# Self-attention scores in fp32 groups of 32 rows, and the cross-attention keys' trip through DRAM started among them, in a two-layer attention kernel

## The chip, the cores and the metric

The kernel runs on the 8 cores of one Trainium2 chip. Each core computes one of eight batch elements and shares nothing with the others. The metric is the device time of the slowest core in microseconds; what is shown of a trace is core 1, the slowest of the profiled execution.

## The reference

x is (8, 256, 128), the context (8, 512, 128); there are 16 heads of 8 columns. Three attentions follow each other, which the kernel calls A, B and C, with a feed-forward net between B and C.

```
# A: self-attention, causal, window 64, with a slope per head
mask = (j <= i) & (i - j < 64);  bias = slopes[h] * (j - i)
s = where(mask, q @ k.T / sqrt(8) + bias, -1e9)
x = layernorm(x + softmax(s) @ v @ swo + sbo)
# B: cross-attention on the context, no mask
x = layernorm(x + mha(q=x, k=mem, v=mem))
x = layernorm(x + gelu(x @ w1 + b1) @ w2 + b2)
# C: cross-attention of another layer, both sides RMS-normed, key mask
out = rmsnorm(x + mha(q=rmsnorm(x), k=rmsnorm(mem), v=rmsnorm(mem)) @ Wo)
```

## The kernel before

**Order.** `ORDER` (L61) is a list of steps written out by hand, such as `SA0.1@12`: step S (scores) of stage A, query tile 0, part 1, in PSUM banks 1 and 2; `+2` adds two idle products ahead of it, which keep TensorE busy (`keep_warm`, L348). Every engine walks the same list and does its share of each step, in that order. A step waits for the semaphores of what it reads and for its banks to be emptied. Queries go in two tiles (t = 0, 1) of 128 rows. XT and CT transpose x and the context, Q, K and V are the projections, X the score products whose maxima VectorE takes, M brings the negated maxima into the query operand, S the score products in transposed form that ScalarE exponentiates, P the product with the values, R, D, W and O division and output projection, N the norm; T, U, F, G and Y are the feed-forward net, BO the biases, CN the norms of the context.

**Operands.** fp32 queries and keys are split into three bf16 parts. Six pairs of parts (`PAIRS`) of the 8 columns of a head are stacked in 48 rows, with 16 more rows for maxima, slopes or mask, so that one bf16 product over 64 rows (half of the array) gives fp32 scores. Eight heads share each half (`LOCAL`). The stacked queries `qst` are made by QS: products of `qs` with selecting matrices `sel` (12 of 128x128 a step, L530), evacuated by ScalarE (L632). `sel` is made by VectorE, eight multiplications of a loaded pattern (L677). The keys of A are stacked in the same way, by KS: 24 products with `sel_k`, a loaded constant of 768 KB, and 8 with the slopes in `own` (L516, L518), evacuated by VectorE (L820). The keys of B and C are stacked by DRAM: ScalarE and GpSimd split them (L615, L622, L914 to L918), SP stores the parts in `k_parts_B` (L304) and gathers them into `kst` in four transfers (L311).

**Stage A before.** The maxima (L361, L390) are 64x64 tiles, in two steps a tile: band mask products, then 16 products with stacked operands. VectorE writes `negmax`, GpSimd splits it in three (L884 to L889), M transposes the parts (L542), and ScalarE or VectorE adds them to `qst` (L642, L818). Then S (L423) has 16 products of 64 rows by 128 columns with 64 moving columns, and ScalarE takes exponentials of 128x1024 (L635). KB stands behind the first S step of A, MA's four steps ahead of it or close by.

**Loads.** SP issues x, `ident`, `early` (the A weights and columns), `marks` (identity, bands, the selecting pattern), `sel_k`, `own`, the context `cin`, `cross` (weights of B and C), then the constant rows of `kst` for B; later the stacking of B's keys, `feed`, and the same for C. GpSimd issues `rows` (vectors) and the mask. The order on SP is the order above.

Of the kernel before, what the change touches and what calls it, by code (L numbers as in the profile page):

```python
# [7 lines left out]
ALU = mybir.AluOpType  # L8
# [9 lines left out]
DH = D // H  # L18
P = 128
# [18 lines left out]
HALF = P // 2  # L38
LOCAL = H // 2
ROW_M, ROW_1, ROW_X = 0, 3, HALF - DH * NG  # L40
QUADS = H // 4
# [20 lines left out]
XTA@1 KA@3+2 QA@6 VA@2 KSA.1@4 KSA.0@2 QSA1.0@0 QSA0.1@3 QSA0.0@6 CN KSA.2@4 KSA.3@1 XA0.0@02 XA0.1@34 QSA1.1@0  # L62
xA1.0@12 xA1.1@56 mA0.0@0 CTB@1 MA0.1@4 MA1.0@3 SA0.0@56 MA1.1@4 KB@0 SA0.1@12 PA0.0 PA0.1 SA1.0@56 PA0.2 PA0.3
RA0 SA1.1@12 DA0@0 BO@4 PA1.0 PA1.1 WA0@0 CTC@6+1 OA0@2 PA1.2 NA0 PA1.3 RA1 VC@4+1 DA1@2+1 XTB0@5 QB0@0+1 WA1@4
OA1@1+3 NA1 QSB0.0@6 QSB0.1@4+1 xB0.0@12 XTB1@0 xB0.1@56 VB@4 XB0.3@10 xB0.2@23 QB1@4 xB0.4@56+1 mB0.0@1
SB0.1@01 QSB1.0@4+1 XB0.7@23 SB0.0@01 xB0.5@56 mB0.1@4 QSB1.1@2 xB1.0@01 SB0.3@34 XB0.6@25 mB0.2@6+2 SB0.2@01
# [3 lines left out]
DB1@5+1 XTC0@3 QC0@6 WB1@1 OB1@5+1 QSC0.0@2 NB1 QSC0.1@1 XC0.0@34 TB1@2 XC0.1@56+1 xC0.3@01 UB1@4 XC0.4@23+4  # L70
mC0.0@4 FB1@5 SC0.1@01 GB1 XC0.2@24+2 YB1 xC0.5@56 SC0.0@01+1 XC0.6@23+1 XTC1@0 QC1@1+2 PC0.0 MC0.1@5 XC0.7@60
mC0.2@1 QSC1.0@4 QSC1.1@5 SC0.5@23 XC1.1@61 SC0.3@45 XC1.0@06 SC0.2@23 XC1.3@01 SC0.4@45 XC1.5@23 mC0.3@6 PC0.1
# [23 lines left out]
BY_ACT = ("XT", "CT", "Q", "K", "V", "QS", "S", "W", "T", "U")  # L96
BY_DVE = ("X", "M", "D", "O", "F", "BO", "KS")


def splits(step):  # L100

    return step.name == "Q" or (step.name == "K" and step.stage == "A")


def by_act(step):
    return step.name in BY_ACT or (step.name == "M" and step.other)


class Plan:
# [3 lines left out]
    def __init__(self, order):  # L113
# [3 lines left out]
        for s in self.steps:  # L117
            if s.name == "X":
                made = [(s.key + (g,), s.banks[g:g + 1]) for g in range(2)]
            else:  # L120
                made = [(s.key, s.banks)] if s.banks else []
            for key, mine in made:
                numbers = self.act_at if by_act(s) else self.dve_at
# [21 lines left out]
def score_step(stage, slot):  # L145

    return slot // 4 if stage == "A" else slot


def max_step(stage, slot):  # L150
    return slot // 4 if stage == "A" else slot // 2


def one_batch(nc, a, out, plan):
# [3 lines left out]
    with ExitStack() as ctx:  # L158
# [13 lines left out]
        kst = [sb(f"kst{i}", [P, LOCAL, LK], BF16) for i in range(3)]  # L172
# [28 lines left out]
        ident, early, marks = sb("ident", [P, P]), sb("early", [P, 3 * P + 13 + LOCAL]), sb("marks", [P, 6 * P], BF16)  # L201
        cross, feed = sb("cross", [P, 9 * P]), sb("feed", [P, 2 * FF])
        cols, slot_cols = early[:, 3 * P:3 * P + 13], early[:, 3 * P + 13:]
        w_self = early[:, 0:3 * P].rearrange("p (i n) -> p i n", n=P)
        identb, band, first_band = (marks[:, i * P:(i + 1) * P] for i in range(3))
        sel_slot = marks[:, 3 * P:].rearrange("p (i n) -> p i n", n=P)
        sel, sel_k = (sb(name, [P, LOCAL, 3, P], BF16) for name in ("sel", "sel_k"))
        own = sb("own", [2 * ROW_X, P + LOCAL * LQ], BF16)
        own_rows, own_extra = own[:, 0:P], own[:, P:].rearrange("p (l k) -> p l k", k=LQ)
# [11 lines left out]
        q_col, k_col = {"A": cols[:, 0:1], "B": cols[:, 2:3]}, {"A": cols[:, 1:2], "B": cols[:, 3:4]}  # L221
        gq_col, gc_col, b1_cols, bv_cols = cols[:, 4:5], cols[:, 5:6], cols[:, 6:10], cols[:, 10:12]
        one_rows = cols[:, 12:13]
        w_of = {"A": [w_self[:, i, :] for i in range(3)], "B": [w_cross[:, i, :] for i in range(3)],
# [6 lines left out]
        early_loaded, marks_loaded = sem("early_loaded"), sem("marks_loaded")  # L231
# [33 lines left out]
        def banks_of(key):  # L265
            mine = plan.banks[key]
            return ps[:, mine[0], :] if len(mine) == 1 else ps[:, mine[0]:mine[0] + 2, :]

        def split_of(step, src):

            if step.name == "K":
# [778 lines left out]
```

## Time and profile before

| | us |
|---|---|
| median of 3 runs (127.8 to 129.83) | 128.0 |
| span of the profiled execution, slowest core | 128.1 |
| spans of the 8 cores | 125.1 to 128.1 |
| TensorE, VectorE, ScalarE, GpSimd busy | 99.8, 81.3, 70.8, 43.5 |
| SP's issues of `early`, `marks`, `sel_k`, `cin`, `cross` start at | 1.7, 2.2, 2.7, 3.6, 4.1 |

The span of the profiled execution is the time from the first to the last instruction of its slowest core, and stands within 0.1 us of the median. Busy TensorE time counts overlapping products once and includes the idle products. The page cuts the span in 40 slices of 3.2 us. "Chain" means the chain of work that ended last, followed back from the last instruction to what released each step.

### The profile page before, as it was taken

The numbers are of one execution on the slowest core, as the hardware profiler recorded it, in microseconds if no ns is written. First come the engines' busy times: TensorE is split into PE (matmuls) and PEld (weight loads), VectorE is DVE, ScalarE is ACT, GpSimd is POOL, SyncE is SP. The second block draws the span as 40 slices with busy tenths as digits, with TensorE's granted clock in tenths as the row PEclk, the third lists the DMA queues.
The fourth block names the chain that finished last, engine by engine and source line by source line (L and its number), as shares of the span: only waits on it lengthen the run. The fifth ranks groups of instructions, "written<-read, shape, count | busy, mean of one in ns | idle before, by whom it ended". The sixth has DMA issues, their size and how long they took to land.

```text
span 128.1 us, 3719 instructions; the slowest of 8 cores (125.1 to 128.1 us)
## 1 busy us (share of the span) xinstructions
PE 99.8 (78%) x1502; PEld 63.4 (49%) x1502; DVE 81.3 (63%) x199; ACT 70.8 (55%) x117; POOL 43.5 (34%) x133
## 2 busy tenths in 40 slices
PE   0582999788797549798889799877878968889950
PEld 0271395565683416363555458644543835557620
DVE  4099353992295516989899530567969989953052
ACT  4140033268734402398666999635694597699510
POOL 8990024362632302203423166303315233360011
PEclk9998569999999965799999999999999999999999
DMA  3899710001418850000000033640000000000001
GB/s 64 173 265 227 256 43 5 0 0 51 160 47 183 181 132 8 3 0 0 5 0 5 0 123 128 150 101 0 0 0 3 5 0 5 0 0 5 5 0 41
DMA packets 5648, 7.61 MB, mean 59 GB/s; under 512 B 528, under 2 KB 5024, under 8 KB 5568
## 3 DMA queue, kind: packets, MB, share of 16 engines
q1 hardware_dynamic: 5456, 6.72, 19.8%
q0 software_dynamic: 176, 0.66, 2.3%
q8 instruction: 12, 0.20, 0.6%
q14 instruction: 4, 0.03, 0.1%
HBM read 5.66 MB, written 1.70 MB: 57 GB/s over the span
## 4 chain that ended last, share of the span: by engine, by line
PE 29%; DVE 28%; ACT 16%; DMA 12%; issue 5%; POOL 5%; SPq 2%; POOLq 1%; DVEq 0%
DVE negmax L715 19%; ACT probs L635 10%; DMA kst<-k_parts_B 6%; PE pv L454 5%; PE ps L530 4%; PE ps L398 4%; DMA marks<-in_c_marks_dram 4%; PE ps L516 4%; DVE sel L677 3%; DMA k_parts_B<-ks 3%; PE ps L518 2%; PE ps L351 2%; PE ps L542 2%; PE ps L507 2%; POOL rs L895 1%
## 5 line engine op out<-in xcount | busy, mean ns | idle before, releaser
L715 DVE TENSOR_REDUCE negmax<-ps 128x1 f32<-128x512 f32 (+3 forms) x62 | 44.0, 768 | 6.3 <-PE ps L398 6.0
L635 ACT ACTIVATE probs<-ps 128x1024 f32<-128x1024 f32 x36 | 35.1, 1032 | 5.8 <-PE ps L430 4.4
L454 PE MATMUL pv<-probs,vp 128*32 128x128 f32 (+1 forms) x640 | 20.0, 265 | 1.2 <-ACT probs L635 1.0
L398 PE MATMUL ps<-kst,qst 64*128 64x512 bf16 x64 | 12.9, 415 | 6.1 <-DMA kst<-k_parts_B 3.2
L454 PEld LDWEIGHTS pv<-probs,vp 128*32 128x32 f32 x640 | 15.1, 109 | 4.3 <-ACT probs L635 2.1
L632 ACT ACTIVATE qst<-ps,early 128x512 bf16<-128x512 f32 x12 | 8.1, 687 | 15.5 <-PE ps L530 15.4
L895 POOL TENSOR_TENSOR rs<-ms,minushalf 128x1 f32<-128x1 f32 x10 | 5.8, 581 | 29.0 <-DVE ms L769 17.7
L351 PE MATMUL ps<-idle 128*128 128x512 bf16 x36 | 12.6, 403 | 1.6 <-DVE negmax L715 0.8
L430 PE MATMUL ps<-qst,kst 64*128 64x128 bf16 x256 | 11.5, 217 | 1.2 <-ACT qst L642 0.9
L642 ACT CAST qst<-ps 3x256 bf16<-3x256 f32 (+1 forms) x18 | 6.9, 384 | 6.5 <-PE ps L542 6.4
L530 PE MATMUL ps<-qs,sel 128*128 128x128 bf16 x144 | 10.4, 232 | 0.1
L430 PEld LDWEIGHTS ps<-qst,kst 64*128 64x128 bf16 x256 | 7.6, 94 | 5.6 <-ACT qst L642 1.7
L884 POOL CAST mparts<-negmax 128x4 bf16<-128x4 f32 (+1 forms) x12 | 2.5, 207 | 22.6 <-DVE negmax L715 19.0
L530 PEld LDWEIGHTS ps<-qs,sel 128*128 128x128 bf16 x144 | 9.3, 105 | 1.0 <-issue 0.5
L398 PEld LDWEIGHTS ps<-kst,qst 64*128 64x128 bf16 x64 | 3.0, 94 | 12.0 <-issue 6.2
L751 DVE TENSOR_SCALAR den<-ps 128x16 f32<-128x16 f32 x6 | 1.0, 173 | 10.9 <-PE ps L547 10.9
L516 PE MATMUL ps<-ks,sel_k 128*128 128x256 bf16 x24 | 5.2, 342 | 2.8 <-DVE ks L744 2.8
L542 PE MATMUL ps<-marks,mparts 128*128 128x128 bf16 x48 | 6.1, 222 | 1.7 <-POOL mparts L889 0.9
L818 DVE TENSOR_TENSOR qst<-ps,qst 128x256 bf16<-128x256 f32 (+1 forms) x11 | 5.3, 490 | 3.0 <-PE ps L542 3.0
L820 DVE CAST kst<-ps 128x512 bf16<-128x512 f32 x4 | 2.8, 692 | 5.6 <-PE ps L518 5.6
L542 PEld LDWEIGHTS ps<-marks,mparts 128*128 128x128 bf16 x48 | 2.9, 97 | 5.8 <-issue 2.2
L351 PEld LDWEIGHTS ps<-idle 128*128 128x128 bf16 x36 | 3.5, 105 | 4.1 <-ACT probs L635 1.2
(128 smaller groups left out, 151.7 us busy)
## 6 DMA issues: line engine op xcount, KB each, us to landing
sel_k<-in_c_sel_k_dram SPq DMA_DIRECT2D x1, 768.0 KB, 8.0
kst<-k_parts_B SPq DMA_DIRECT2D x4, 192.0 KB, 3.8
kst<-k_parts_C SPq DMA_DIRECT2D x4, 192.0 KB, 4.1
rows<-in_vectors_dram POOLq DMA_DIRECT2D x1, 640.0 KB, 12.3
cross<-in_cross_dram SPq DMA_DIRECT2D x1, 576.0 KB, 13.6
feed<-in_feed_dram SPq DMA_DIRECT2D x1, 512.0 KB, 8.2
k_parts_B<-ks SPq DMA_DIRECT2D x1, 384.0 KB, 3.6
k_parts_C<-ks SPq DMA_DIRECT2D x1, 384.0 KB, 2.6
```

The costliest lines, as they stand in the source:

```text
L351: nc.tensor.matmul(dst.rearrange("p (a b) -> p a b", b=P), idle[:, :], idle[:, :].rearrange("p (o b) -> p o b", o=1).to_broadcast([P, 4, P ...
L398: nc.tensor.matmul(both[g], q[half_rows(g), n, :], k[half_rows(g), n, :], start=True, stop=True).then_inc(dve_filled, 1)
L430: mm = nc.tensor.matmul(dst[:, g, c * P:(c + 1) * P], k[half_rows(g), n, c * P:(c + 1) * P], q[half_rows(g), n, :], start=(c == 0), stop=( ...
L454: mm = nc.tensor.matmul(pv[32 * j:32 * j + 32, t, dst:dst + n], vp[i][:, 2 * t + c if s == "A" else c, 4 * quad + j, :], probs[t][:, src:s ...
L516: nc.tensor.matmul(to, sel_k[:, 2 * n + j, part, :], ks[:, part, 0:LQ], start=(j == 0 and part == 0), stop=False, skip_group_check=True)
L530: mm = nc.tensor.matmul(dst[:, j * P:(j + 1) * P], sel[:, 4 * n + j, part, :], qs[:, t, part, :], start=(j == 0 and part == 0), stop=(j == ...
L542: mm = nc.tensor.matmul(dst[:, j * P:(j + 1) * P], mparts[t][:, n * slots + j, :], identb, start=(j == 0), stop=(j == slots - 1), skip_gro ...
L632: ins = nc.scalar.activation(qst[t][:, 4 * n:4 * n + 4, :], src.rearrange("p (l q) -> p l q", q=P), ACT.Identity, bias=one_rows)
L635: ins = nc.scalar.activation(probs[t][:, n * 1024:(n + 1) * 1024].rearrange("p (g n) -> p g n", g=2), src, ACT.Exp, scale=SCALE)
L642: ins = nc.scalar.copy(qst[t][mine, n * slots:(n + 1) * slots, :], src[mine, 0:slots * P].rearrange("p (l q) -> p l q", q=P))
L715: return nc.vector.tensor_reduce(dst, src, AX.X, ALU.max, negate=True)
L895: nc.gpsimd.tensor_tensor(rs[:, t:t + 1], ms[:, t:t + 1], minushalf[:, 0:1], ALU.pow).then_inc(power_done[t], 1)
```

## The change

Stage A's scores no longer use stacked bf16 parts. Four heads' keys or queries lie in four groups of 32 rows: two heads' 16 key columns, a row for the maximum and two for the slopes. Queries lie in the same rows with the other head's rows set to zero. Scores are fp32 products over one group of 32 rows. Two weight matrices each for keys and queries (`KA.0`, `KA.1`, `QA.0`, `QA.1`) give these layouts directly, the slopes by an fp32 product of one row. ScalarE evacuates the first of each, VectorE the second. KS and QSA are gone, with `sel_k`, `own`, the pattern and the multiplications. Maxima of A are written in fp32 into `m_own`; M is one step a tile, four fp32 transposes, added by VectorE; GpSimd splits nothing in A.

CTB and KB stand between the first and the second tile's maxima of A, ahead of xA1. So the keys of B are split and sent to DRAM while A's scores are computed.

In B and C the heads are numbered otherwise, `sel` is loaded (384 KB, the half for each half of the rows), and QS becomes one step a tile: 24 products of 64 rows, alternating between the halves of the array, into two banks, both evacuated by ScalarE. The loads are in another order, with `ident`, `slopes` and `cols` on ScalarE's queue, and the values' weights (`early_v`) by themselves. XTA has seven idle products ahead of it.

```diff
-XTA@1 KA@3+2 QA@6 VA@2 KSA.1@4 KSA.0@2 QSA1.0@0 QSA0.1@3 QSA0.0@6 CN KSA.2@4 KSA.3@1 XA0.0@02 XA0.1@34 QSA1.1@0
-xA1.0@12 xA1.1@56 mA0.0@0 CTB@1 MA0.1@4 MA1.0@3 SA0.0@56 MA1.1@4 KB@0 SA0.1@12 PA0.0 PA0.1 SA1.0@56 PA0.2 PA0.3
+XTA@1+7 KA.0@3 KA.1@4 QA.0@5 QA.1@6 VA@2 CN XA0.0@01 XA0.1@34 CTB@5 KB@2 xA1.0@01 xA1.1@34 MA0@6
+MA1@2 SA0.0@01 SA0.1@34 PA0.0 PA0.1 SA1.0@56 PA0.2 PA0.3
-OA1@1+3 NA1 QSB0.0@6 QSB0.1@4+1 xB0.0@12 XTB1@0 xB0.1@56 VB@4 XB0.3@10 xB0.2@23 QB1@4 xB0.4@56+1 mB0.0@1
-SB0.1@01 QSB1.0@4+1 XB0.7@23 SB0.0@01 xB0.5@56 mB0.1@4 QSB1.1@2 xB1.0@01 SB0.3@34 XB0.6@25 mB0.2@6+2 SB0.2@01
+OA1@1+3 NA1 QSB0@46 xB0.0@12 XTB1@0 xB0.1@56 VB@4 XB0.3@10 xB0.2@23 QB1@4 xB0.4@56+1 mB0.0@1
+SB0.1@01 QSB1@42 XB0.7@23 SB0.0@01 xB0.5@56 mB0.1@4 xB1.0@01 SB0.3@34 XB0.6@25 mB0.2@6+2 SB0.2@01
...
+        k_own, q_own = sb("k_own", [P, 2, PAD + LQ]), sb("q_own", [P, 2, 2, LQ])
+        m_own = [sb(f"m_own{t}", [P, 4, P]) for t in range(QT)]
...
             sp.dma_start(x[0][:, :, :], a["x"].rearrange("(t p) d -> p t d", p=P)).then_inc(x_loaded, 16)
-            sp.dma_start(ident[:, :], a["c_ident"]).then_inc(ident_loaded, 16)
             sp.dma_start(early[:, :], a["early"]).then_inc(early_loaded, 16)
             sp.dma_start(marks[:, :], a["c_marks"]).then_inc(marks_loaded, 16)
-            sp.dma_start(sel_k[:, :, :, :].rearrange("p l i n -> p (l i n)"), a["c_sel_k"]).then_inc(sel_k_loaded, 16)
-            sp.dma_start(own[:, :], a["c_own"]).then_inc(own_loaded, 16)
             sp.dma_start(cin[:, :, :], a["ctx"].rearrange("(t p) d -> p t d", p=P)).then_inc(ctx_loaded, 16)
+            sp.dma_start(early_v[:, :], a["early_v"]).then_inc(early_v_loaded, 16)
             sp.dma_start(cross[:, :], a["cross"]).then_inc(cross_loaded, 16)
+            sp.dma_start(sel[:, :, :, :].rearrange("p j i n -> p (j i n)"), a["c_sel"]).then_inc(sel_loaded, 16)
...
+        def group_rows(g, n):
+            return slice(HALF * g + GROUP * n, HALF * g + GROUP * (n + 1))
...
                                 mm = nc.tensor.matmul(both[g][BLK * half:BLK * half + BLK, j * P:(j + 1) * P],
-                                                      q[half_rows(g), 4 * n + j, half * BLK:half * BLK + BLK],
-                                                      k[half_rows(g), 4 * n + j, key:key + 2 * BLK],
+                                                      q_own[rows_of, j // 2, j % 2, query:query + BLK],
+                                                      k_own[rows_of, j // 2, key:key + 2 * BLK],
                                                       start=False, stop=(j == 3), skip_group_check=True)
...
                                 mm = nc.tensor.matmul(dst[:, g, at:at + BLK],
-                                                      k[half_rows(g), first + j, key:key + 2 * BLK],
-                                                      q[half_rows(g), first + j, c * BLK:c * BLK + BLK],
+                                                      k_own[rows_of, j // 2, key:key + 2 * BLK],
+                                                      q_own[rows_of, j // 2, j % 2, query:query + BLK],
                                                       start=False, stop=(j == 3 and c == 1), skip_group_check=True)
...
+                elif name == "K" and s == "A":
+                    pe.wait_ge(slopes_loaded, 16)
+                    nc.tensor.matmul(dst[:, 0:LQ], slopes[:, n * P:(n + 1) * P], slopes[:, 2 * P:], start=True,
+                                     stop=False)
+                    pe.wait_ge(early_loaded, 16)
+                    pe.wait_ge(act_emptied, ACT_AT["XT", "A", None, 0] + 1)
+                    mm = nc.tensor.matmul(dst[:, 0:LQ], w_own[:, n, :], x_pad[:, PAD:], start=False, stop=True)
...
+                elif name == "M" and s == "A":
+
+                    pe.wait_ge(dve_emptied, max(DVE_AT["X", "A", t, i, 1] for i in range(2)) + 1)
+                    pe.wait_ge(ident_loaded, 16)
+                    for j in range(4):
+                        mm = nc.tensor.transpose(dst[:, j * P:(j + 1) * P], m_own[t][:, j, :], ident[:, :])
...
+            def stack_queries(step):
+
+                _, s, t, _ = step.key
+                both = [empty_banks(step.key + (half,)) for half in range(2)]
+                keep_warm(both[0], step.warm)
+                pe.wait_ge(sel_loaded, 16)
+                made = 2 * SPLIT_AT["Q", s, t, 0]
+                pe.wait_ge(split_steps, made + 1)
+                for part in range(3):
+                    if part == 2:
+                        pe.wait_ge(split_steps, made + 2)
+                    for j in range(4):
+                        for half in range(2):
+                            mm = nc.tensor.matmul(both[half][:, j * P:(j + 1) * P], sel[half_rows(half), j, part, :],
+                                                  qs[half_rows(half), t, part, :], start=(j == 0 and part == 0),
+                                                  stop=(j == 3 and part == 2), skip_group_check=True)
+                            if j == 3 and part == 2:
+                                mm.then_inc(act_filled if by_act(step, step.key + (half,)) else dve_filled, 1)
...
         def _(act):
+            act.dma_start(ident[:, :], a["c_ident"]).then_inc(ident_loaded, 16)
+            act.dma_start(slopes[:, :], a["c_slopes"]).then_inc(slopes_loaded, 16)
+            act.dma_start(cols[:, :], a["cols"]).then_inc(cols_loaded, 16)
...
-            def selections():
-
-                dve.wait_ge(marks_loaded, 16)
-                for slot in range(LOCAL):
-                    nc.vector.tensor_scalar(sel[:, slot, :, :], sel_slot, slot_cols[:, slot:slot + 1], None, ALU.mult
-                                            ).then_inc(sel_set, 1)
...
+                if step.name == "K":
+                    return nc.vector.tensor_scalar(k_own[:, 1, PAD:], src[:, 0:LQ], k_own_col[:, 1:2], None, ALU.add)
+                for i in range(2):
+                    ins = nc.vector.tensor_scalar(q_own[:, 1, i, :], src[:, 0:LQ], q_mask[:, i:i + 1],
+                                                  q_own_col[:, 2 + i:3 + i], ALU.mult, ALU.add)
```

## Rows read from the trace of the kernel before

**Rows 1.** Page: busy tenths of VectorE and ScalarE in 40 slices of 3.2 us.

```profile
DVE  4099353992295516989899530567969989953052
ACT  4140033268734402398666999635694597699510
```

**Rows 2.** Chain that ended last, core 1: start us, length us, what.

```profile
2.19 4.89 DMA marks<-in_c_marks_dram
7.10 3.62 DVE sel L677 x8
...
12.05 0.80 PE ps L516 x3
...
16.39 3.10 PE ps L530 x36
...
39.18 7.31 DMA kst<-k_parts_B
```

**Rows 3.** Timeline around B's start: start us, length us, engine, line, operation.

```profile
42.65 0.69 ACT L632 ACTIVATE qst<-ps,early 128x512 bf16<-128x512 f32 x1 [1.50 <-PE ps L530]
...
43.77 0.35 DVE L783 SCALAR_TENSOR_TENSOR x<-z,rs,rows 128x128 f32<-128x128 f32 x1 [0.51 <-POOL rs L895]
...
46.74 0.61 PE L398 MATMUL ps<-kst,qst 64*128 64x512 bf16 x2 [3.24 <-DMA kst<-k_parts_B]
...
47.46 2.36 DVE L715 TENSOR_REDUCE negmax<-ps 128x2 f32<-128x1024 f32 x2 [3.33 <-PE ps L398]
...
48.22 2.08 PE L507 MATMUL ps<-cross,ctxTB 128*128 128x128 f32 x8
```

**Rows 4.** Timeline of stage A, same columns.

```profile
6.25 1.22 PE L501 MATMUL ps<-x_pad,early 128*128 128x256 f32 x2 [0.27 <-DMA early<-in_early_dram]
...
7.26 1.06 PE L498 MATMUL ps<-x_pad,early 128*128 128x256 f32 x2
...
8.12 1.09 PE L507 MATMUL ps<-early,x_pad 128*128 128x128 f32 x8
...
22.13 0.39 PE L390 MATMUL ps<-kst,qst 64*64 64x128 bf16 x16
22.60 4.82 DVE L715 TENSOR_REDUCE negmax<-ps 128x4 f32<-128x512 f32 x6
...
26.34 0.66 PE L485 MATMUL ps<-ident,cin 128*128 128x128 f32 x4 [0.16 <-DVE negmax L715]
...
28.03 0.40 PE L423 MATMUL ps<-qst,kst 64*128 64x64 bf16 x16
...
28.85 1.08 PE L501 MATMUL ps<-ctxTB,cross 128*128 128x512 f32 x2
...
32.20 0.65 PE L454 MATMUL pv<-probs,vp 128*32 128x64 f32 x32 [0.57 <-ACT probs L635]
...
34.05 0.44 PE L547 MATMUL ps<-ident,raw 128*128 128x128 f32 x2
```

**Rows 5.** DMA issues of the span: KB each, us from issue to landing.

```profile
sel_k<-in_c_sel_k_dram SPq DMA_DIRECT2D x1, 768.0 KB, 8.0
...
cross<-in_cross_dram SPq DMA_DIRECT2D x1, 576.0 KB, 13.6
...
cin<-in_ctx_dram SPq DMA_DIRECT2D x1, 256.0 KB, 12.7
...
early<-in_early_dram SPq DMA_DIRECT2D x1, 202.5 KB, 4.5
marks<-in_c_marks_dram SPq DMA_DIRECT2D x1, 192.0 KB, 4.9
```

**Rows 6.** Groups by line and shape: count, busy us, mean ns, idle before.

```profile
L390 PE MATMUL ps<-kst,qst 64*64 64x128 bf16 x64 | 1.6, 216 | 0.0
```

**Rows 7.** Two stretches: busy us (count) by engine, granted clock, DMA share, GB/s.

```profile
12.00:22.60 10.60, 10.47 (x88) 6.09 (x88) 4.80 (x15) 2.04 (x3) 2.08 (x2) 0.70 0.35 115
46.60:52.00 5.40, 5.26 (x20) 2.86 (x20) 3.49 (x4) 0.91 (x3) 0.78 (x4) 0.50 0.08 23
```

## What the change does to the time, predicted from the rows

> **What bounds the kernel now.** I read the page's slices and chain first, to see which stretch is empty; then the chain of waits in order of time, to see what the start hangs on; then the timelines of core 1, the slowest, for durations; last the stretches, for the clock. The reader is to see this. From about 50 us on either VectorE or ScalarE is nearly always busy, and the work there is maxima and exponentials, which this change leaves alone. Up to 46.7 us both have long holes [rows 1]. The chain runs through a constant's arrival (7.1 us), eight multiplications that make `sel`, KS products, 36 QS products in one piece, later KB, and the cross keys' trip to DRAM and back, which ends at 46.5 [rows 2]. The last wait before B is that DMA. The other operand of B's first product, `qst`, was ready long before: ScalarE's first copy for tile 0 ends at 43.34, and the norm of tile 1 ends at 44.1 [rows 3]. So two paths meet at 46.7: the keys by DRAM, last by 3.2 us, and self-attention with its norm. Both hang on the first 29 us.
>
> **What the change takes out of the start.** It takes the 768 KB `sel_k` and the `own` load, the eight `sel` multiplications (3.62 us), the splits of both A operands on VectorE, 32 KS products with 4 evacuations, 48 QS products with 4 evacuations, and GpSimd's splits for the four MA steps. From VA's end (9.2) to the first maximum (22.60) the kernel before does nothing else for the maxima [rows 2, 4]. KB moves from behind the first SA step to between the halves of A's maxima, so that the DRAM trip starts early.
>
> **The new start, step by step.** (1) `early` landed at 6.2 us [rows 4]. It is issued half a microsecond sooner, since `ident` moves to ScalarE's queue, but has 260 KB and not 202.5 [rows 5]. I keep 6.2. (2) Five products of 256 columns (KA.0's slope product lies ahead of the wait), two instructions each. Before, QA's two fill the time from 7.26 to VA's start at 8.12, 0.43 us each, and VA's eight, half as wide, take 1.09, under 0.12 apart when the last one's latency is taken off [rows 4]: a 256-column instruction costs 0.43 slow and 0.22 fast. Seven idle products at the head now keep TensorE busy from about 1 to 4 us, so I take the fast rate: 10 x 0.22 = 2.2, giving 8.4; slow it is 10.5. (3) VA waits for `early_v`, which is behind `ctx` on SP. `marks`, with 586 KB up to its end, landed at 7.1, `sel_k` with 1354 KB at 10.7 (issue at 2.7 plus 8.0); 868 KB would be 8.4 by that line. But `ctx` itself came only at 16.3 [rows 5], later than the line gives, so I take 9.8 (bounds 7.1 and 16.3). VA takes 1.0: 10.8. VectorE does its share of K and Q and the four `ctx` squares beside this; maxima queue behind those squares and are not later than TensorE, if `ctx` is there by 10. (4) One XA step. Before, 16 products of 128 columns in 64x64 tiles took 0.39 us, 0.22 of it the last one's latency [rows 4, 6]: a pace of about 0.012, a quarter of what 128 columns take on the full array, so four tiles run at once. An fp32 product costs four times the columns; P's fp32 products, 32 instructions of 64 columns in 0.65 [rows 4], run four at once too. So 64 x 0.0133 = 0.85, and with 0.25 for band products and hand-over 1.1. Alone each would make it 3.6. Two steps: 13.0. (5) CTB 0.66, its copy 0.69 as ScalarE's of that size, KB 1.0 [rows 3, 4]: 15.3. `cross` must have landed at 14.3; it came at 17.7 behind 1.75 MB [rows 5], now some 0.8 MB is ahead of it on SP, and I estimate 12.8. (6) Two more XA steps, 2.2: 17.5. VectorE follows with the last two of its maxima, whose six cost 4.82 before [rows 4] and cost the same, 1.2 each: 16.4 + 2.4 = 18.8. (7) MA0's four fp32 transposes lie beside the maxima; one addition of 128x512, about 0.69, follows: 19.5. MA1's addition lies beside S, and GpSimd's chain between the two is gone. (8) Four SA steps. Before, 16 products of 64 columns took 0.40 in two row halves at once [rows 4]. By streaming alone four times that pace is 0.85, 1.1 with the band. But the stationary side is now 32 fp32 loads of 128 columns. Where such loads are seen (VA), they keep pace with products 0.116 apart; 32 of them in two row groups would be 1.85. I take 1.5, between 1.1 and 1.9, as neither row settles it; 3.7 if the groups don't overlap at all. Between the steps lie two P pairs of 0.5: 19.5 + 6.0 + 1.0 = 26.5 for DA0, which was at 34.05 [rows 4].
>
> The Trainium skill, page "TensorE: Matmul & The Clock Gate", section "LDWEIGHTS (loading the stationary operand)", has a load cost its columns over 1.2 GHz, 107 ns for 128 columns, however few rows it has. By that page each SA step would be an estimated 1.7 us in two row groups, 0.8 us more than my sum in total; no row here has a 32-row fp32 load to compare.
>
> So self-attention's tail is 7.5 us earlier. From DA0 to NA1 nothing is changed; QSB's 24 products now run in row halves, two at once, so both halves of `qst` are ready when the first was. NA1 frees VectorE at 44.1 - 7.5 = 36.6, and `qst` is ready at 43.34 - 7.5 = 35.8.
>
> **The K side.** From KB's start to the last gather's landing were 46.5 - 28.85 = 17.65 us [rows 2, 4]. The gathers keep their pieces (48 rows, 1 KB), the stores are unchanged, and `feed` and the constants for C still follow them on SP. KB at 14.3 gives 31.95, some 4 us before it is needed. So the wait for the DMA goes, and last next is self-attention's norm and its queries: 4 us of the early keys are not paid out.
>
> **The sum.** B's first maximum starts at 36.6 instead of 47.46 [rows 3]: 10.85. From 46.60 to 52.00 TensorE ran at a granted clock of 0.50, 1.2 GHz, after 3.2 us without work: it was busy 5.26 of 5.40 us, VB took 2.08 against VA's 1.09, and VectorE worked 3.49 [rows 3, 4, 7]. Of its 1.91 us of hole 0.86 lie before the first maximum and are counted; the other 1.05 goes with the low clock. The later QS steps save TensorE about half of 24 x 0.086 us each [rows 2], 3 us for three; where VectorE and ScalarE are the bound it is worth nothing, so between 0 and 3 I take 0.4. The rest, some 79 us, I leave: its order, maxima, exponentials and transfers are the same and shift together. 128.1 - 10.85 - 1.05 - 0.4 = 115.8 for the profiled execution; the median of the runs shown is 0.1 lower, so 115.7.
>
> **Rivals.** *TensorE's fp32 steps are dearer.* The loads don't overlap (SA 1.9) and XA costs up to 2.0, or the clock is low for part of the start: 12.00 to 22.60 ran at 0.70 on average after a hole from 9.2 to 12.05 [rows 4, 7], and the new start has two holes of about 1.4. SA at 1.9 adds 1.6, XA at 2.0 adds up to 3.6: 117.3 to 120.9. Against it: the new holes are half as long, and the pace of tiled products in the rows is that of overlap.
>
> *The constants land late.* If `cross` is as late as before, 17.7, KB stands in TensorE's order ahead of the other two XA steps: 3.4 us, 119.1. For it: `rows`, 640 KB on GpSimd's queue, shares the engines. Against: 0.5 MB less is moved.
>
> *The start is shorter.* `early_v` at 8.4 and SA at 1.1 give 1.4 + 1.6: 112.7.
>
> *The head start isn't kept.* The keys turn last again, by over 4 us of slip in the gathers, or B's middle, where another engine binds, takes the time back: with 10 of the 12.3 us lost, 125.7. Against it: after 50 us the slices show compute that waits for nothing of the start.
>
> *Slower than before.* The 32-row fp32 tiles do not overlap: XA 3.6 and SA 3.7, 4 x 2.5 + 4 x 2.2 = 18.8 more, 134.5. It decides from 12.3 us more, 1.5 for each of the eight steps. Against it: every tiled product in the trace overlaps.
>
> **Numbers.** Forecast case (113.5 to 117.2) 0.55; fp32 steps dearer 0.20; constants late 0.08; shorter 0.09; not kept 0.04; slower 0.04. The likeliest is 115.7. The range goes from below the short case to the dear one, 111.5 to 121.0; the last two cases and the edges are left out. About 2% is what a measurement here can tell from no change. Faster, below 125.4: 0.92; within 2%: 0.04; slower: 0.04.
>
> **What would show it.** A's first maximum at about 12 us (22.6 before); XA 1.1 and SA 1.5 a step; KB's start at 14 to 15; the last gather landed before 33; B's first maximum at 36 to 37, with NA1 or `qst` and not a DMA as the last before it; VB in 1.05 at full granted clock; from there to the end about 79 us. I am wrong if TensorE's clock shows 0.50 in the first 20 us, if XA0.0 waits beyond 11 us for `early_v`, or if a DMA is the last wait before B.

## The result, and the profile after

| | before | after |
|---|---|---|
| median of 4 executions, us | 128.4 (127.8 to 129.83) | 137.6 (135.23 to 143.78) |
| span of the profiled execution, slowest core | 128.1 | 133.6 (its time: 135.58) |
| spans of the 8 cores | 125.1 to 128.1 | 131.2 to 133.6 |
| granted clock of the cores, mean | 0.945 to 0.979 | 0.884 to 0.922 |

The kernel became slower: the ratio is 1.053, with a 95% interval of 1.043 to 1.063. It leaves out the two executions of after above 136 us, in which one to three single cores took 137.8 to 142.0 us at a clock of 0.82 to 0.85; why single cores do that is a question of its own, which the second half of the experiments takes up. The forecast was 115.7 us.

The page of after, core 6, in slices of 3.3 us: TensorE, VectorE, ScalarE and the granted clock [rows 1 has VectorE and ScalarE of before].

```profile
PE   7869887999999986757988899976995868889860
...
DVE  4062629100005557969889840356978969973042
ACT  3331140023213344467656999925785387699610
...
PEclk9955999655555899997799999999999999999999
```

The hole of VectorE has moved and grown: it is nearly empty from 24 to 40 us. TensorE is not. It has a 9 in each of those slices, and in the same slices the granted clock stands at half, or just above it in the first. The timeline of stage A on core 6, TensorE alone (start us, length us, line, operation, tile; L399 is XA, L441 SA, L474 P, L554 DA0; [rows 4] has the same steps of before):

```profile
10.13 2.07 PE L536 MATMUL ps<-early_v,x_pad 128*128 128x128 f32 x8 [1.27 <-DMA early_v<-in_early_v_dram]
...
14.63 1.10 PE L399 MATMUL ps<-k_own,q_own 32*64 32x128 f32 x32
...
17.08 1.10 PE L530 MATMUL ps<-ctxTB,cross 128*128 128x512 f32 x2 [0.77 <-ACT ctxTB L632]
...
23.41 3.07 PE L441 MATMUL ps<-q_own,k_own 32*128 32x64 f32 x32
26.41 0.61 PE L432 MATMUL ps<-marks 64*128 64x256 bf16 x4
26.95 3.67 PE L441 MATMUL ps<-q_own,k_own 32*128 32x64 f32 x32
30.55 1.08 PE L474 MATMUL pv<-probs,vp 128*32 128x64 f32 x32
...
37.27 3.68 PE L441 MATMUL ps<-q_own,k_own 32*128 32x64 f32 x32
40.87 0.69 PE L554 MATMUL ps<-ident,raw 128*128 128x128 f32 x2
```

An SA step took 0.40 us before and takes up to 3.68 now. Two stretches of the same core (columns as in [rows 7]) show that this is work and not waiting, all of it at the lower of the clock's two levels:

```profile
28.00:32.00 4.00, 4.00 (x62) 3.41 (x60) 0.00 (x0) 1.02 (x1) 0.00 (x0) 0.50 0.92 226
...
36.00:40.00 4.00, 4.00 (x62) 3.42 (x55) 0.00 (x0) 1.23 (x2) 0.00 (x0) 0.50 0.00 0
```

The weight loads alone (second busy figure) fill 3.4 of 4 us. What the clock adds is seen on core 0, where the first SA step still ran at the full clock:

```profile
22.95 2.00 PE L441 MATMUL ps<-q_own,k_own 32*128 32x64 f32 x32
24.88 0.39 PE L432 MATMUL ps<-marks 64*128 64x256 bf16 x4
25.20 3.07 PE L441 MATMUL ps<-q_own,k_own 32*128 32x64 f32 x32
```

So the cost has two factors: 2.00 us a step at the full clock, and 1.84 times that at the lower level. On every core TensorE stands empty for 0.93 us ahead of MA1, before the clock falls; on core 7 it falls within MA1, on the other seven inside the SA steps.

The start of B on core 6, in the same view, answers to [rows 3]:

```profile
51.59 0.39 PE L417 MATMUL ps<-kstB,qst 64*128 64x512 bf16 x2 [0.74 <-ACT qst L694]
51.99 0.35 DVE L839 SCALAR_TENSOR_TENSOR x<-z,rs,rows 128x128 f32<-128x128 f32 x1 [0.51 <-POOL rs L961]
52.26 4.72 DVE L765 TENSOR_REDUCE negmax<-ps 128x2 f32<-128x1024 f32 x5
...
53.04 1.16 PE L536 MATMUL ps<-cross,ctxTB 128*128 128x128 f32 x8
```

The wait for the DMA is gone, VectorE comes from NA1 straight to the maxima, and VB takes 1.16 us instead of 2.08, all as forecast. Only it starts at 52.26 us and not at 36.6 (47.46 before). From there to the end are 81.3 us; before they were 80.6. VB's gain went into a new wait in B's middle: `QSB1@42` fills bank 2, which XB0.7 needs next, so XB0.7 waits for both of ScalarE's copies, and VectorE stands behind it:

```profile
59.63 0.39 PE L417 MATMUL ps<-kstB,qst 64*128 64x512 bf16 x2 [1.14 <-ACT qst L694]
60.06 4.75 DVE L765 TENSOR_REDUCE negmax<-ps 128x1 f32<-128x512 f32 x6 [1.10 <-PE ps L417]
```

```profile
59.63 0.39 PE L417 MATMUL ps<-kstB,qst 64*128 64x512 bf16 x2 [1.14 <-ACT qst L694]
...
60.06 4.75 DVE L765 TENSOR_REDUCE negmax<-ps 128x1 f32<-128x512 f32 x6 [1.10 <-PE ps L417]
```

### The profile page after: what moved, and what is told of

It is laid out like the page before. It is cut to its first block, busy times and chain, and to the rows that moved or that the text cites. A ratio compares the mean times of both kernels' runs of the same rounds, so it can differ in the third digit from the quotient of the medians.

```text
span 133.6 us, 3791 instructions; the slowest of 8 cores (131.2 to 133.6 us)
## 1 busy us (share of the span) xinstructions
PE 108.6 (81%) x1553; PEld 72.0 (54%) x1553; DVE 75.4 (56%) x183; ACT 67.3 (50%) x112; POOL 40.7 (30%) x119
## 4 chain that ended last, share of the span: by engine, by line
PE 40%; DVE 24%; ACT 20%; issue 6%; DMA 4%; POOL 2%; ACTq 1%; POOLq 0%; DVEq 0%
DVE negmax L765 15%; PE ps L441 11%; ACT probs L668 11%; PE pv L474 7%; DMA cols<-in_cols_dram 4%; PE ps L399 3%; PE ps L417 3%; POOL rs L961 2%; PE ps L361 2%; ACT hT L683 2%; PE ps L432 2%; PE ps L448 2%; DVE bvb L726 2%; PE ps L542 1%; PE ps L549 1%
## 5 line engine op out<-in xcount | busy, mean ns | idle before, releaser
L765 DVE TENSOR_REDUCE negmax<-ps 128x1 f32<-128x512 f32 (+1 forms) x56 | 39.2, 760 | 3.7 <-PE ps L417 3.3
L474 PE MATMUL pv<-probs,vp 128*32 128x128 f32 (+1 forms) x640 | 21.0, 279 | 0.9 <-ACT probs L668 0.9
L474 PEld LDWEIGHTS pv<-probs,vp 128*32 128x32 f32 x640 | 16.1, 118 | 4.1 <-ACT probs L668 1.7
L441 PEld LDWEIGHTS ps<-q_own,k_own 32*128 32x128 f32 x128 | 14.0, 325 | 1.6 <-issue 1.6
L441 PE MATMUL ps<-q_own,k_own 32*128 32x64 f32 x128 | 14.7, 419 | 0.0
L417 PE MATMUL ps<-kstB,qst 64*128 64x512 bf16 x32 | 6.5, 420 | 3.0 <-ACT qst L694 1.9
L417 PE MATMUL ps<-kstC,qst 64*128 64x512 bf16 x32 | 5.9, 383 | 3.3 <-ACT qst L696 1.5
L674 ACT CAST qst<-ps 3x256 bf16<-3x256 f32 x16 | 5.8, 361 | 5.3 <-PE ps L549 5.2
L448 PE MATMUL ps<-qst,kstB 64*128 64x128 bf16 x128 | 6.2, 228 | 1.2 <-DVE negmax L765 0.9
L765 DVE TENSOR_REDUCE m_own<-ps 128x4 f32<-128x512 f32 (+1 forms) x6 | 5.0, 867 | 3.4 <-PE ps L399 3.2
L448 PE MATMUL ps<-qst,kstC 64*128 64x128 bf16 x128 | 5.7, 217 | 0.2
L916 POOL MEMSET vp<- 128x2048 f32 x3 | 5.4, 1807 | 0.3 <-POOLq L1122 0.3
```

Source lines behind the costliest of these rows:

```text
L417: nc.tensor.matmul(both[g], qst[t][half_rows(g), n, :], kst[s][half_rows(g), n, :], start=True, stop=True).then_inc(dve_filled, 1)
L441: mm = nc.tensor.matmul(dst[:, g, at:at + BLK], k_own[rows_of, j // 2, key:key + 2 * BLK], q_own[rows_of, j // 2, j % 2, query:query + BLK ...
L448: mm = nc.tensor.matmul(dst[:, g, c * P:(c + 1) * P], kst[s][half_rows(g), n, c * P:(c + 1) * P], qst[t][half_rows(g), n, :], start=(c == ...
L474: mm = nc.tensor.matmul(pv[32 * j:32 * j + 32, t, dst:dst + n], vp[i][:, 2 * t + c if s == "A" else c, 4 * quad + j, :], probs[t][:, src:s ...
L674: ins = nc.scalar.copy(qst[t][mine, n * 2:(n + 1) * 2, :], src[mine, 0:2 * P].rearrange("p (l q) -> p l q", q=P))
L765: return nc.vector.tensor_reduce(dst, src, AX.X, ALU.max, negate=True)
```

## Experiments

Twelve runs were made, of eleven kernels. The theory after the result: an SA step is set by its 32 loads of 128 fp32 columns, which run one after another although they lie in different row groups, and the granted clock falls on top. The rival: the 32-row products themselves don't overlap in streaming.

### Half the loads, the same columns

A stationary block of keys serves two heads, so 16 loads do the work of 32, and each product streams 128 columns instead of 64.

```diff
-                    for j in range(4):
+                    for i in range(2):
...
-                                mm = nc.tensor.matmul(dst[:, g, at:at + BLK],
-                                                      k_own[rows_of, j // 2, key:key + 2 * BLK],
-                                                      q_own[rows_of, j // 2, j % 2, query:query + BLK],
+                                to = dst[:, g, :].rearrange("p (j c q) -> p c j q", c=2, q=BLK)[:, c, 2 * i:2 * i + 2, :]
+                                mm = nc.tensor.matmul(to, k_own[rows_of, i, key:key + 2 * BLK],
+                                                      q_own[rows_of, i, :, query:query + BLK],
```

> SA of A with one stationary block of keys for the two heads that share it: 16 instead of 32 load instructions a step, and products of 128 moving columns instead of 64, so that the columns streamed are the same. Loads theory (SA is paced by fp32 loads of 128 columns, one after another, 0.057 us each at the full clock and 0.113 at half): a step falls from 2.0 (full) and 3.6 (half) to about 1.0 and 1.9, the four give back 7 to 9 us, span 125 to 127. Streams theory (the products of the two 32-row groups run one after another): same columns, so 3.6 a step stays, 133 to 134. Clock theory (the step is slow because the clock fell for a reason of its own): steps of about 1.9, span 127 to 129.

Core 1, timeline of stage A:

```profile
23.29 1.16 PE L442 MATMUL ps<-q_own,k_own 32*128 32x128 f32 x16
...
28.70 1.16 PE L442 MATMUL ps<-q_own,k_own 32*128 32x128 f32 x16
...
29.79 0.44 PE L554 MATMUL ps<-ident,raw 128*128 128x128 f32 x2
```

The streamed columns are the same, the loads half: 2.00 became 1.16 at the full clock, so (2.00 - 1.16) / 16 = 0.053 us a load. The rival would have left 2.00. All eight cores of this execution have 1.16 in all four steps and a granted clock of 1.00 there. On core 1 DA0 came at 29.79 instead of 40.87, B's first maximum at 39.78, and the profiled execution took 124.48 us (after: 135.58; before on the same chip: 129.01). But of five executions three took 135.2 to 136.5, with one to three single cores at 126.7 to 134.7 while the others stayed at 117 to 123, so the median is 135.16, still above before.

### The same products in bf16

```diff
-        k_own, q_own = sb("k_own", [P, 2, PAD + LQ]), sb("q_own", [P, 2, 2, LQ])
+        k_own, q_own = sb("k_own", [P, 2, PAD + LQ], BF16), sb("q_own", [P, 2, 2, LQ], BF16)
```

> The keys and queries of A as bf16 in the same 32-row groups: leaves out the low parts of A's operands, nothing else. Loads theory: bf16 loads of 128 columns were 22 ns apart before, so SA is 0.4 to 0.6 us and the clock stays full; span about 122. If the 32-row groups themselves were the cost, whatever the type, SA stays well above 1 us. For XA both say about 0.4, and VectorE's 0.69 to 1.2 a step then hides it, gain there at most 2 us.

One execution, 123.87 us. It leaves out the low parts of A's keys and queries. The tiles are as many and as small as in after, but each product is one pass instead of two, with a bf16 load. Core 6:

```profile
24.43 0.61 PE L441 MATMUL ps<-q_own,k_own 32*128 32x64 bf16 x16
...
28.57 0.41 PE L441 MATMUL ps<-q_own,k_own 32*128 32x64 bf16 x16
```

At the full clock a step is 0.41, as the stacked bf16 step of before [rows 4]; 0.61 is the same step at the lower clock. So groups of 32 rows cost nothing by themselves; fp32 in them does. The expectation that the clock stays full missed: on five of the eight cores at least one SA step ran at the lower level.

### The clock held up

Three idle products ahead of each SA step of after; the 32 loads stay.

```diff
-MA1@2 SA0.0@01 SA0.1@34 PA0.0 PA0.1 SA1.0@56 PA0.2 PA0.3
-RA0 SA1.1@12 DA0@0 ...
+MA1@2 SA0.0@01+3 SA0.1@34+3 PA0.0 PA0.1 SA1.0@56+3 PA0.2 PA0.3
+RA0 SA1.1@12+3 DA0@0 ...
```

> Three idle products of 512 columns on the whole array ahead of each of the four SA steps (0.65 us each at full clock, 1.3 at half). Clock theory, if full-array products hold the clock up: SA 2.0 instead of 3.6 in all four, 4.8 gained for 2.6 spent, span 131 to 132. Loads theory says only that a step can't fall under 2.0; if the clock falls all the same, the products cost 1.3 each and the span is 137 to 138.

131.02 us median (130.53 to 136.57), 1.013 of before (1.006 to 1.021): better than after, no better than before. On core 5, the slowest:

```profile
30.48 2.00 PE L441 MATMUL ps<-q_own,k_own 32*128 32x64 f32 x32
33.00 0.82 PE L361 MATMUL ps<-idle 128*128 128x512 bf16 x3
34.08 2.00 PE L441 MATMUL ps<-q_own,k_own 32*128 32x64 f32 x32
36.01 0.44 PE L554 MATMUL ps<-ident,raw 128*128 128x128 f32 x2
```

All four steps take 2.00 at a clock of 1.00, although the pause of 0.93 us ahead of MA1 is there as in after. From the first idle product (22.81) to DA0 are 13.2 us, and each three idle products take 0.75 of it, so 10.2 without them. In after, from M's end to DA0, it was 17.8 on core 6 (23.09 to 40.87) and 17.3 on core 3 (20.69 to 38.01): the low clock cost 7.1 to 7.6. With shared blocks it is 29.79 - 22.96 = 6.8, so the other half of the loads costs 3.4, which is 4 x 0.84.

### Early keys, in the kernel before

The order of before, with CTB and KB moved between the halves of A's maxima, and nothing else of the change.

```diff
-XA0.0@02 XA0.1@34 QSA1.1@0
-xA1.0@12 xA1.1@56 mA0.0@0 CTB@1 MA0.1@4 MA1.0@3 SA0.0@56 MA1.1@4 KB@0 SA0.1@12
+XA0.0@02 XA0.1@34 CTB@5 KB@6 QSA1.1@0
+xA1.0@12 xA1.1@56 mA0.0@0 MA0.1@4 MA1.0@3 SA0.0@56 MA1.1@4 SA0.1@12
```

> The kernel before with CTB and KB alone moved, to between the first two X steps of A and the second two: the part of the change that starts the DRAM trip early, by itself. The keys were last by 3.2 us before; with KB some 4 us earlier (24 to 25 instead of 28.85) the wait goes and the norm of A is last: B's first maximum at 45 to 46 instead of 47.5 and no low clock there, span 124.5 to 126.5. If the time is lost in A (KB stands before the second X steps, 2.3 us of TensorE), it comes out at 127 to 129.

It became slower, 132.32 us (131.7 to 132.72), ratio 1.023 (1.014 to 1.031). Both expectations missed. The DMA wait ahead of B is gone, but B's first maximum starts at 51.88 us on core 1 (47.46 before). One cause is GpSimd's queue:

```profile
27.70 1.15 POOL L914 TENSOR_TENSOR kr<-kr,ks 128x512 f32<-128x512 f32 x1 [7.65 <-ACT kr L622]
...
30.70 0.22 POOL L884 CAST mparts<-negmax 128x8 bf16<-128x8 f32 x1
...
31.78 0.58 PE L542 MATMUL ps<-marks,mparts 128*128 128x128 bf16 x4 [2.81 <-issue]
...
35.16 1.02 ACT L635 ACTIVATE probs<-ps 128x1024 f32<-128x1024 f32 x1 [1.59 <-PE ps L423]
```

The keys' split stands ahead of the splits of A's maxima. M waits for those, 2.81 us, and the first exponential of A came at 35.16 (28.47 before). The other 3.9 us of that are not split up: KB and query products stand ahead of the last maxima too, which ended at 30.34 instead of 27.42, and the products from M to the first exponential ran at the lower clock. The change takes GpSimd out of A's M steps, so this wait can't arise there.

### The second query pair's bank, idle products in B and C, keys late

These start from the kernel with shared key blocks.

```diff
 run on banks:
-SB0.1@01 QSB1@42 XB0.7@23 SB0.0@01 ...
+SB0.1@01 QSB1@24 SB0.0@01 XB0.7@23 ...
 run on idle products:
-... QSB0@46 ... QSB1@42 ... QSC0@21 ... QSC1@45 ...
+... QSB0@46+1 ... QSB1@42+3 ... QSC0@21+2 ... QSC1@45+2 ...
 run on late keys:
-... XA0.1@34 CTB@5 KB@2 xA1.0@01 xA1.1@34 MA0@6
-MA1@2 SA0.0@01 SA0.1@34 ...
+... XA0.1@34 xA1.0@01 xA1.1@34 MA0@6
+MA1@2 CTB@5 SA0.0@01 KB@2 SA0.1@34 ...
```

> The kernel with shared key blocks in A's score steps, and in stage B the second pair of query products in banks 2 and 4 instead of 4 and 2, its first half ahead of SB0.0, so that XB0.7 no longer follows ScalarE's copies of bank 2 directly. Theory (a wait on a bank took B's gain back): the hole of 1.15 us ahead of XB0.7 shrinks to under 0.5, B and with it the span get 0.5 to 1.1 us shorter than the 124.5 us of the kernel with shared key blocks alone, and single cores' granted clock in B falls later or not at all. Rival (B's pace is set by VectorE's maxima, which have other work queued): the hole moves, the time stays within 0.4 us of 124.5.

> The kernel with shared key blocks, and idle products of TensorE ahead of the query half products: one and three in B, two and two in C. Theory (TensorE is now too thin in B and C: the products that the change dropped there had held the granted clock up): the clock of B and C stays at 1.00 on nearly every core, milestones after B's first maximum come 1 to 2 us earlier relative to it, about 122.5 to 123.5 us. Rival (the low clock in B costs nothing, since VectorE's maxima set the pace): the clock is higher and the time within 0.5 us of 124.5, or up to 0.8 us longer by the idle products themselves.

> The kernel with shared key blocks, but the cross-attention's keys made late again: CTB behind A's last mask step, KB behind the first score step, as the kernel before has them. Theory (the early keys are worth what their landing would be late): KB starts near 23.5 instead of 17.0, the keys land some 17.7 us later at 41 to 42, B's first maximum comes at 42 to 43 instead of 39.8, and the time is 1.5 to 3 us longer, 126 to 127.5 us. Rival (the keys' way through DRAM is shorter when nothing else is sent): the keys land by 39, B's first maximum stays within 0.5 us, and since A's mask steps come 1 us earlier without KB, the time is the same or shorter.

Their shortest executions took 124.94, 129.65 and 123.42 us, their medians are 136.42, 136.01 and 133.23; all the others had single cores at 130.5 to 136.4. So the whole times decide nothing, and I read single cores.

Banks: the wait ahead of XB0.7 fell from 1.15 us to 0.3, but on core 2 the next maximum still waits 0.61 for its products. On core 2, at the full clock throughout, from B's first maximum to that next one were 44.65 - 37.34 = 7.31 us, against 47.63 - 39.78 = 7.85 on core 1 with shared blocks alone. So about 0.5 us at best; on core 1 of the same run the clock fell in VB, and it was 8.55.

Idle products: the clock of most cores rose to 0.985, and nothing was won: core 2, from B's first maximum (37.29) to its end (120.5), took 83.2 us, and with shared blocks alone 81.6 (38.40 to 120.0); the mean clock of the whole core was 0.986 and 0.945. On this core the low clock in B and C costs less than what holds it up. The theory fell.

Late keys: KB's product began at 22.74 on core 1 instead of 17.0, and the gathers were issued some 6 us later, at 30.08 instead of 24.3. B's first maximum came at 39.46, with 0.17 us of wait before it; with early keys it was 39.78 on that core.

```profile
30.08 2.48 SPq L322 DMA_DIRECT2D kstB<-k_parts_B  x4
...
38.91 0.13 PEld L417 LDWEIGHTS ps<-kstB,qst 64*128 64x128 bf16 x2 [1.31 <-issue]
```

With B's first maximum at 39 us the early keys are worth nothing: late ones are just in time, and A's maxima are not held up by KB. The expected 1.5 to 3 us missed; what the rival had, a first maximum within 0.5 us, came.

### What makes single cores 13 us longer

The slowest core of the run on banks (core 3, 136.4 us) shows it. Timeline of core 3, then of core 2 of the same execution:

```profile
12.00 2.08 PE L536 MATMUL ps<-early_v,x_pad 128*128 128x128 f32 x8 [0.84 <-DMA early_v<-in_early_v_dram]
...
17.06 1.98 PE L399 MATMUL ps<-k_own,q_own 32*64 32x128 f32 x32
...
40.60 2.08 PE L442 MATMUL ps<-q_own,k_own 32*128 32x128 f32 x16
```

```profile
9.26 1.16 PE L536 MATMUL ps<-early_v,x_pad 128*128 128x128 f32 x8 [1.28 <-DMA early_v<-in_early_v_dram]
...
12.06 1.10 PE L399 MATMUL ps<-k_own,q_own 32*64 32x128 f32 x32
...
26.25 1.16 PE L442 MATMUL ps<-q_own,k_own 32*128 32x128 f32 x16
```

Every product of stage A took about 1.8 times as long on core 3. It had been at the half rate since its first product, paused 0.84 us ahead of VA, and did not rise until 47 us. The six other cores that began at the half rate had their values' weights in time, no pause there, and rose at 12 to 14 us. A pause at the half rate does not decide it alone: core 6 of after fell to it in QA, paused 1.27 us ahead of VA and was back at the full rate in its second XA step.

Core 3 is one kind of long core: its granted clock reads 0.975 in the records. Most other long cores read 0.82 to 0.88, and none of those was traced. The nearest that was is core 6 of the run on idle products (127.8 us, 0.902). It had the full rate through XA and lost it behind the pause ahead of MA1, also with shared key blocks:

```profile
20.67 1.02 PE L542 MATMUL ps<-ident,m_own 128*128 128x128 f32 x4 [0.93 <-issue]
...
22.17 2.08 PE L442 MATMUL ps<-q_own,k_own 32*128 32x128 f32 x16
```

The idle products of the last kernels were aimed at these pauses. The reordered kernel was set down before this was seen, to bring A's first maximum forward.

The reordered kernel adds the bank change, idle products in B and C, both slope products of KA first, and this order:

```diff
-... QA.1@6 VA@2 CN XA0.0@01 XA0.1@34 CTB@5 KB@2 xA1.0@01 xA1.1@34 MA0@6
+... QA.1@6 CN XA0.0@01 XA0.1@34 xA1.0@56 CTB@2 xA1.1@01 KB@3 MA0@5 VA@4
```

> Shared key blocks, the second query pair's banks as in the run on banks, idle products in B and C, and the head in another order: A's third to fourth XA steps ahead of the keys, CTB and KB between them, VA behind KB, the two slope products of KA together ahead of both main products. Theory (A's start is a chain of TensorE work that VectorE waits for): A's first maximum 1 to 1.5 us earlier, B's first maximum at 38 to 39 and, with the steady clock in B and C, 120.5 to 122.5 us. Rival (TensorE's total work ahead of A's scores is the same, so the order of it only moves holes): B's first maximum at 39.5 to 40 and the time within 1 us of the run on banks.

127.25 us (127.01 to 127.35), 0.986 of before (0.982 to 0.991), no expectation met, and within 2% of before. It exchanged single long cores for a half rate somewhere in XA on all eight cores of the profiled execution: on the slowest, core 0, which has a granted clock of 0.998 in the records, all four XA steps took 1.98, and TensorE reached the full rate at 27 us, ahead of the SA steps.

Two kernels then filled the pauses. The first is the one with shared blocks, with `VA@2+3`, `KB@2+2` and `MA1@2+3`. The second has shared blocks, late keys, the bank change and `XTA@1+9 ... VA@2+3 ... MA1@2+3`.

> The kernel with shared key blocks, and three idle products of TensorE ahead of VA, two ahead of KB and three ahead of MA1, places where TensorE stood empty for 0.8 to 1.8 us in stage A. Theory (a core that is still at the half rate when TensorE pauses ahead of VA stays there through stage A, 14 us longer, as core 3 of the run on banks did, and a core may lose the full rate in the pauses after it): no core spends stage A at the half rate, every execution is at 122 to 126 us, and the median is within 1.5 us of 124.5. Rival (the half rate in A comes from something that idle products don't touch): cores of 131 to 136 us turn up in half of the executions as before.

> Shared key blocks, the cross-attention's keys late, the second query pair's banks as in the run on banks, and idle products ahead of VA (three), ahead of MA1 (three) and two more at the head (nine instead of seven). Theory (what is left to win is the rate of the head: cores that reach the full rate ahead of the slope product have their first score step 2.5 us earlier): all cores rise ahead of the slope product at 5 us, B's first maximum comes at 36.5 to 38 us on all of them, spans of 117 to 120, and 120 to 122.5 us in all. Rival (the rise comes at its own time, whatever fills the head): cores still differ by 2.5 us at VA, and the time is 123 to 125 us with the two products more costing 0.5.

The first: 124.41 us in the median and six executions from 123.95 to 124.54, ratio 0.958 (0.954 to 0.961). The second: 124.21, from 122.05 to 124.43, ratio 0.955 (0.950 to 0.960). No core was above 122.7 us. In the second's profile all cores reach the full rate by the end of the first slope product, on seven of eight it holds through the head, and XA starts at 10.6 to 12.4 us; on the cores of the first kernel that start slow it is 13.5 to 14.3. Core 3:

```profile
0.98 4.02 PE L361 MATMUL ps<-idle 128*128 128x512 bf16 x9 [0.98 <-DVE idle L711]
...
6.31 0.70 PE L513 MATMUL ps<-x_pad,early 128*128 128x256 f32 x2
...
8.96 0.81 PE L361 MATMUL ps<-idle 128*128 128x512 bf16 x3
9.88 1.16 PE L536 MATMUL ps<-early_v,x_pad 128*128 128x128 f32 x8
```

These ran on another chip than the one with shared blocks, so that kernel ran again, beside one with only `VA@2+3`, on a third chip.

> The kernel with shared key blocks once more, unchanged, now next to the kernel with three idle products ahead of VA alone, on one chip. Theory (cores that pause TensorE ahead of VA while still at the half rate, or lose the full rate in A, make the executions of 131 to 136 us): two or more of five executions are at 131 to 136 us with one or two single cores that much longer. Rival (it was the chip): all five at 123 to 125.5 us.

> The kernel with shared key blocks and three idle products ahead of VA, nothing else. Theory (the pause ahead of VA is the one that counts): no core spends stage A at the half rate from its start, all executions at 124 to 125 us. Rival (the later pauses, ahead of KB and MA1, count as well): some cores lose the full rate at 17 to 22 us, and one or two of five executions are at 129 to 136 us.

Shared blocks alone: 135.65 us in the median, five of six executions at 132.5 to 136.4, one at 124.92. With the three products ahead of VA: 126.37, five executions from 123.92 to 130.98. So the long cores of the shared kernel are not those of one chip. But it never ran on the chip of the two kernels with filled pauses, so their steadiness is compared across chips; on one chip only the products ahead of VA are. Filling that pause took away the cores above 130, but two executions still have cores at 127 to 129. That is in line with the rival, by which the later pauses count as well; those two were not traced.

## Why the prediction was wrong

By its steps, on cores 3 and 6 of after. On core 3 the steps up to KB held. (1) `early` landed at 5.2 on core 6 and before 5.6 on core 3. (2) The fast rate that I took was right on core 3: QA ended at 8.4, as summed. On five cores the products ran at the half rate (1.22 us a pair instead of 0.70), QA ended at 10.9 to 11.6, the slow case (10.5), and on core 6 the rate fell in the midst of QA. The idle products at the head bring the full rate only on some cores; this was a sure term in the sum, and should have been a range. (3) VA began at 9.4 to 10.1 on the two cores, 9.8 forecast. (4) XA's step was 1.10 us, as forecast. (5) KB began at 14.7 on core 3 and 17.1 on core 6, 14.3 forecast. `cross` was not late. Of the signs of being wrong one showed: a granted clock of 0.50 within 20 us, on core 6 at 8 to 12. (6, 7) M ended at 20.7 and 23.1, 19.5 forecast.

The step that failed is (8), the price of an SA step. From M's end to DA0 core 3 took 38.01 - 20.69 = 17.3 us where I had 7.0; core 6 took 17.8. I had called the overlap of the loads open between 1.1 and 1.9, with 3.7 if the groups don't overlap at all, and took 1.5. At the full clock the step measured 2.00, just above the upper bound, because the loads don't overlap at all: 32 at 0.053 fill 1.7 of it. That the bound came so near was luck: it had 0.116 us a load and two at once, and the runs show half of that a load and one at a time. The reason I took the middle, that tiled products had overlapped everywhere in the trace, was about streaming. XA and P agree with loads as the measure: P loads 32 columns a product and takes 0.65 / 32 = 0.020 us each [rows 4], XA loads 64 and takes 0.034, SA loads 128 and takes 0.063, although SA streams half of XA's columns. Alone these two would also fit streaming in four tiles at once, as the sum had XA; the SA steps with and without shared loads are what decides. The second part I had no term for: the clock fell to 0.50 on all eight cores, on seven of them inside the SA steps, where TensorE never paused, and a step took 3.68. Why it fell is open; idle products ahead of each step kept it up on all eight cores, and half the loads on all eight cores of one execution, though not on core 6 of the later run on idle products. I had looked for a low clock behind pauses only. Of the 10.3 us on core 3, 3.2 are the loads (10.2 at the full clock, where I had 7.0); 7.1 are the clock, on SA, on the bands (0.61 for 0.39) and on P (1.08 for 0.65).

The Trainium skill, page "TensorE: Matmul & The Clock Gate", section "LDWEIGHTS (loading the stationary operand)", had led to an estimated 1.7 us a step with two row groups loading at once. The runs put the step at 2.00 at the full clock, with loads of 0.053 us, half of the page's figure, one after another; so 1.7 came near by the same luck. At the lower level it was 3.68 / 32 = 0.115 us a load, near that figure. Its direction, more than streaming, was right.

The slow rival (134.5) came nearest in time, but by luck: SA cost 3.7 as it had priced, but as 2.00 times the low clock, and XA cost 1.1, not 3.6; the loads and the clock did it, not the streams. Nearest in mechanism was the rival of dearer fp32 steps, with loads that don't overlap (SA 1.9) and a low clock for part of the start, which it priced at 120.9 at most. The slow rival was given 0.04 because every tiled product of before overlaps, which says nothing of a step bound by loads.

The K side was right and mattered little: no DMA is the last wait before B. It was not even needed, as the run with late keys shows. After B's first maximum I had 79.2 us, and it took 81.3: VB's 1.05 was won as forecast, and 1.1 was lost to the bank of `QSB1`, which I had not followed through the order; the 0.4 for QS in halves was not seen, and 0.6 is not placed. So 133.6 is 115.8 plus 3.6 for the start on core 6, 10.8 from M to DA0, 1.3 from DA0 to B's first maximum, at the low clock at first, and 2.1 after it.

Sharing the key blocks takes the loss away on most cores (124.5 to 124.9 us in the executions without a long core), but not in the medians, 135.2 and 135.7, because of the single long cores. With the pauses filled as well the change is worth 4.2%, and 4.5%, 0.955 of before, with late keys, the other bank and two more idle products at the head; 10% was forecast.

## What to carry to other kernels

Count the loads of the stationary operand by their columns, one after another, however few rows each has, and compare that with the streamed columns: where the loads are more, share one load among several moving operands before changing anything else. Don't take a full TensorE clock for granted in a stretch that is bound by fp32 loads, even if TensorE is never idle there: here it stood at 0.50. And follow each bank that a moved step fills to its next user: a wait of 1.1 us stood two steps behind the edit.

## What was not expected of the hardware

The granted clock fell to 0.50 and stayed there for some 20 us with TensorE busy 4.00 of 4.00 us. With three idle bf16 products of 512 columns ahead of each step, it stayed at 1.00 through the same steps.

The clock in the profile can stand at 1.00 while the products run at half rate. Core 3 of the run on banks, 12 to 46 us, with XA at 1.98 us where core 2 takes 1.10:

```profile
12.00:46.00 34.00, 32.76 (x351) 23.37 (x352) 10.18 (x26) 7.23 (x11) 5.86 (x7) 1.00 0.32 82
```

The rate is to be read from the duration of a known product, not from that column alone.

What a core does in its first 12 us can decide its next 30. With shared key blocks, cores of one execution with the same work differed by 12 to 19 us in most executions; with eight idle products in three pauses by at most 5, though on another chip. What decides in the first place whether a core starts at the full rate stays open; with nine idle products at the head all eight cores of the one profiled execution had it by the first main product of KA, and with seven one to six of eight in the profiled executions of the kernels that share the head of after.
